# Moving the last four skip additions of GpSimd and the cast of the bits to later stages

**Trace summary.** The page is one execution under the profiler, slowest core; times in us unless marked ns, Lnnn a source line. Parts: engine busy times, 40 slices in busy tenths (PEclk is TensorE's granted clock), DMA queues, the critical chain, the costliest instruction groups (busy, mean ns, idle before and its releaser), DMA issues.

```text
span 625.6 us, 8640 instructions; the slowest of 8 cores (617.6 to 625.6 us)
## 1 busy us (share of the span) xinstructions
PE 558.9 (89%) x3297; PEld 379.9 (61%) x3297; DVE 533.0 (85%) x793; ACT 261.4 (42%) x292; POOL 259.2 (41%) x167
## 2 busy tenths in 40 slices
PE   1885799999999999997989998898999879888998
PEld 1552587787878878785657743344544445556665
DVE  2699599999998999998897349999889799899993
ACT  2655222232222222320423211114555658898981
POOL 1378986765676656730220100017667720300300
PEclk9999799999999999999899999998999979998999
DMA  6946069999786877871300500000000100000000
GB/s 198 260 115 120 2 82 135 124 102 116 109 100 120 80 109 89 102 82 21 80 1 2 186 0 1 1 0 2 0 1 1 48 20 2 2 3 1 1 19 18
DMA packets 24098, 38.37 MB, mean 61 GB/s; under 512 B 3605, under 2 KB 8469, under 8 KB 24058
## 3 DMA queue, kind: packets, MB, share of 16 engines
q1 hardware_dynamic: 24058, 37.83, 36.9%
HBM read 37.14 MB, written 0.69 MB: 60 GB/s over the span
## 4 chain that ended last, share of the span: by engine, by line
PE 27%; DVE 20%; issue 4%; ACT 1%; POOL 0%; DVEq 0%; ACTq 0%
PE psum L918 9%; DVE sb_work L1745 6%; PE psum L1594 2%; PE psum L1559 2%; PE psum L976 2%; PE psum L1548 2%; PE psum L945 2%; DVE sb_choice L1134 2%; PE psum L998 1%; DVE sb_x L1079 1%; PE psum L969 1%; DVE sb_stats L1085 1%; PE psum L1577 1%; DVE sb_work L1134 1%; DVE sb_v_top L1259 1%
## 5 line engine op out<-in xcount | busy, mean ns | idle before, releaser
L582 POOL TENSOR_TENSOR sb_region_c<-sb_region_a,sb_region_b 128x2048 f32<-128x2048 f32 x31 | 116.2, 3751 | 53.9 <-DVE sb_kv_low L639 53.3
L622 PE MATMUL psum<-sb_kv_high,sb_windows_high 128*128 128x512 f32 x320 | 125.9, 394 | 10.3 <-PEq L293 5.4
L918 PE MATMUL psum<-sb_region_d,sb_region_b 128*128 128x512 f32 x256 | 126.4, 619 | 3.3 <-DVE sb_work L1225 3.3
L571 ACT CAST sb_kv_high<-sb_region_c 128x2048 fp32r<-128x2048 f32 x31 | 59.1, 1908 | 162.7 <-PE psum L622 151.8
L622 PE MATMUL psum<-sb_kv_low,sb_windows_high 128*128 128x512 f32 x320 | 125.2, 391 | 0.0
L622 PE MATMUL psum<-sb_kv_high,sb_windows_low 128*128 128x512 f32 x320 | 125.0, 391 | 0.0
L1745 DVE TENSOR_SCALAR_CACHE_REDUCE sb_work<-psum,sb_small 128x1024 f32<-128x1024 f32 x64 | 79.7, 1276 | 1.9 <-PE psum L1548 1.4
L639 DVE TENSOR_TENSOR sb_kv_low<-sb_region_c,sb_kv_high 128x1792 fp32r<-128x1792 f32 x31 | 74.5, 2402 | 7.2 <-ACT sb_kv_high L571 7.2
L664 DVE TENSOR_TENSOR sb_region_c<-psum,sb_turned_ctx 128x2048 f32<-128x2048 f32 x31 | 71.0, 2291 | 7.5 <-PE psum L622 5.2
L622 PEld LDWEIGHTS psum<-sb_kv_high,sb_windows_high 128*128 128x128 f32 x320 | 60.4, 189 | 26.2 <-issue 13.8
L669 DVE TENSOR_REDUCE sb_region_a<-sb_region_c 128x256 f32<-128x2048 f32 x31 | 70.5, 2274 | 0.0
(11 more groups left out here) (248 smaller groups left out, 826.6 us busy)
## 6 DMA issues: line engine op xcount, KB each, us to landing
sb_windows_high<-k_parts SPq DMA_DIRECT2D x32, 256.0 KB, 6.2
sb_windows_low<-k_parts SPq DMA_DIRECT2D x32, 256.0 KB, 8.0
sb_x<-x SPq DMA_DIRECT2D x4, 1024.0 KB, 12.9
sb_region_c<-ctx SPq DMA_DIRECT2D x16, 256.0 KB, 7.5
sb_turned_ctx<-ctx_turned SPq DMA_DIRECT2D x32, 128.0 KB, 3.4
sb_region_d<-L_xattn_Wkv SPq DMA_DIRECT2D x4, 512.0 KB, 4.2
sb_keys<-L_ffn_weight SPq DMA_DIRECT2D x1, 1024.0 KB, 8.6
sb_x<-L_ffn_expert_w SPq DMA_DIRECT2D x1, 1024.0 KB
```

What stands on the lines that cost most here:

```text
L571: nc.scalar.copy(m.kv_high[:, u, :], m.kv[:, u, :]).then_inc(kv_high, 1)
L582: nc.gpsimd.tensor_tensor(four(m.kv[:, g % 2, :]), v[:, :, g, :].unsqueeze(2).to_broadcast(shape), c[:, :, g, :].unsqueeze(3).to_broadcast ...
L622: last = nc.tensor.matmul(m.psum[:, NC * u + lc, :], weights, rows[:, u, chunk], start=(mc == 0 and n == 0), stop=(mc == lc and n == len(p ...
L918: last = nc.tensor.matmul(out[:, u, :], cT[:, c, t, :], m.w_kv[:, c, column:column + D], start=(c == 0), stop=(c == NC - 1 and n < NT))
```

**Starting point.**

| | us |
|---|---|
| time, median of 3 runs (lowest to highest) | 625.24 (623.22 to 626.06) |
| profiled execution: its time | 627.58 |
| its span on the slowest core (6) | 625.6 |
| spans of the other cores | 617.6 to 622.6 |
| TensorE busy | 558.9 (89%) |
| VectorE busy | 533.0 (85%) |
| ScalarE busy | 261.4 (42%) |
| GpSimd busy | 259.2 (41%) |
| GpSimd's 16 skip additions (L420) | 24.7 |

**Task.**

```python
def _L0_xattn_ref(v, k, bias, x1, x2, num_heads):      # H = D // 8 groups of 8 rows
    kv = vr[:, :, :, None, :] * x2r[:, :, None, :, :]
    k_f = jnp.fft.rfft(k, n=fft_size)
    y = jnp.fft.irfft(jnp.fft.rfft(kv, n=fft_size) * k_f, n=fft_size)[..., :L]
    y = y + kv * skip
    out = jnp.einsum('bhijl,bhil->bhjl', y, x1r)
...
x = x + jnp.tanh(g_xattn[0]) * _L0_xattn_ref(_layernorm(x), L0_xattn_k, fside_S2_0, ctx_2048, ctx_2048, 8)
x = x + jnp.tanh(g_ffn[0]) * _L0_ffn_ref(_layernorm(x), ...)      # 16 experts, the top 128 tokens of each
x = x + jnp.tanh(g_xattn[1]) * _L1_xattn_ref(_layernorm(x), ctx_2048, ...)
x = x + jnp.tanh(g_ffn[1]) * _L1_ffn_ref(_layernorm(x), ...)
```

**Modification.** The last four skip additions (tiles 9, 11, 13 and 15) leave the first block; GpSimd makes them at the end of its part of the second block, from the same places of `skip_stage`. VectorE's cast of the first column of `bits` moves from the end of the first block to the start of the third.

```diff
@@ load_and_transpose
     TILES = [*range(0, NT, NQ), *range(1, NT, NQ)]
+    m.last_tiles = TILES[-GROUP:]
...
             dve.wait_ge(small_loaded, 16 * len(smalls))
-            nc.vector.tensor_copy(m.bits_f[:, :, 0], m.bits[:, 0:STEPS, 0]).then_inc(consts_ready, 1)
...
             for g in range(GROUPS):
-                for t in range(GROUP * g, GROUP * (g + 1)):
-                    skip_add(t)
+                if g + 1 < GROUPS:
+                    for t in range(GROUP * g, GROUP * (g + 1)):
+                        skip_add(t)
                 if g + 2 < GROUPS:
                     deviations(g + 2)
@@ convolve, gpsimd
                 split_last(g)
                 if g + 2 < NG:
                     form(g + 2)
+            for n, t in enumerate(m.last_tiles):
+                nc.gpsimd.tensor_tensor(m.x[:, t, :], m.x[:, t, :], m.skip_stage[:, n, :], ALU.add)
@@ mix_route_and_project, vector
         nc.vector.memset(m.v_top[:], 0.0).then_inc(v_step, 1)
+        nc.vector.tensor_copy(m.bits_f[:, :, 0], m.bits[:, 0:STEPS, 0])
         nc.vector.tensor_copy(m.cand[:, 0, :], m.bits[:, 0, :]).then_inc(cand_ready, 1)
```

**Effect.** The kernel needs nearly the same time, 0.38% less.

| | before | after |
|---|---|---|
| time, median of 20 runs each, us | 624.73 | 621.61 |
| ratio, 95% interval | | 0.9962 (0.9950 to 0.9973) |
| profiled execution, time | 627.58 | 620.88 |
| its span on the slowest core | 625.6 (core 6) | 618.9 (core 1) |
| VectorE's subtraction (L383, after L384) starts to first convolution matmul starts, all 8 cores | 6.75 to 6.79 | 4.07 to 4.10 |

What follows compares the result with a forecast made beforehand. The prediction took GpSimd, last engine at the first stage's barrier, to set when the convolution begins. A gain of 2.2 us and a return of 0 gave 625.2 - 2.2 = 623.0 us, between 620.9 and 625.0 us.

Steps and rivals of the forecast that it cites:

- GpSimd sets the end of the first block, not VectorE: First block's barrier: GpSimd's four additions end at 65.30 us, VectorE's last gate at 63.06 us; removing them gains 2.2 us.
- The first matmul follows the last engine by 0.5 us, and the windows aren't in the way: Convolution start: TensorE starts 0.50 us behind the last engine, near 63.6 us; its sequencer, not a DMA, ends its idling.
- VectorE's subtraction ahead of its last gates keeps its 2.69 us: End of first block: VectorE's 2.69 us subtraction stays, so its gate still ends at about 63.06 us.
- this same blocking at the convolution's end: Convolution: VectorE's subtraction of two SBUF operands grew from 2.30 to 3.59 us, seemingly waiting until GpSimd's operation is over.
- The whole convolution moves forward, and a faster TensorE clock in its first group is worth nothing: Convolution: all moves forward by 2.2 us; an earlier clock rise adds nothing, as the second group waited for VectorE's split.
- The additions cost nothing at the convolution's end: Convolution's end: four additions of about 1.3 us start after the split ending at 283.02 us, end near 288 us; return 0.
- The slower outcome of 628.1 us: Convolution's end: VectorE lacks slack from 285.31 us; additions holding its gates and reductions up for 5.1 us would give 628.1 us.
- The cast falls in VectorE's waiting time behind the barrier: After the convolution: the cast fits the 1.22 us VectorE waited ahead of its first addition of mixed rows at 297.51 us.

**Why the prediction was right, and the step that was too small.**

The prediction was 623.0 us from 625.2 us, a gain of 2.2 us, with a range of 620.9 to 625.0 us. The kernel took 621.61 us, from 624.73 us, inside the range and 1.4 us below the forecast, and the ratio gives a gain of 2.4 us (0.9962, interval 0.9950 to 0.9973). The main cause: GpSimd's last four additions were the last work of the first block, and a barrier stands behind it. Without them the first matmul of the convolution came 2.68 us earlier on each of the eight cores: it starts 4.07 instead of 6.75 us behind the start of VectorE's last subtraction of the block. Below, this is called the distance. All that follows came earlier with it, as the convolution (223.8 and 224.0 us at the median core) and the rest of the program (329.4 us both times) kept their lengths within 0.3 us.

- *GpSimd sets the end of the first block, not VectorE.* Right. With the cast alone moved the distance stayed at 6.75 us; with the four additions alone moved it was 4.15 us.
- *The first matmul follows the last engine by 0.5 us, and the windows aren't in the way.* Right: it came 0.47 us behind VectorE's gates, and what ended TensorE's wait was again its sequencer at the barrier.
- *VectorE's subtraction ahead of its last gates keeps its 2.69 us.* This is the step that failed. It took 2.27 us, so the start of the convolution moved by 2.68 us and not by 2.2 us. Its 2.69 us held a wait: it reads two SBUF operands, and an addition on GpSimd was running when it started. With one of the four additions kept in the first block, ended 3.5 us ahead of VectorE's last gate, the subtraction took 2.69 us again and the distance was 4.48 to 4.49 us. The prediction used this same blocking at the convolution's end and read the row of 2.69 us as undisturbed. The cast was read the same way, though nothing in the forecast's sum hangs on it: its 1.13 us were 0.15 us in the same place without additions beside it. The Trainium skill, in "SBUF — State Buffer", section "Who interferes with whom", states that a VectorE instruction with two SBUF inputs contends with a GpSimd instruction that reads SBUF, and that the ports they share are an exclusive lock, so that the second to come blocks. The 2.69 and 2.27 us agree, and so does the addition that started behind the subtraction and took 3.31 us where an undisturbed one took 1.25 us.
- *The whole convolution moves forward, and a faster TensorE clock in its first group is worth nothing.* Right. On the slowest core the first group lasted 9.25 us to the start of the second before, and 9.27 us after (65.58 to 74.85 us); in both a wait for VectorE's subtraction ended ahead of the second (0.59 and 0.58 us). On two cores after the change the granted clock stayed at 2.4 GHz through the whole group, and it lasted 9.29 and 9.26 us all the same, with 2.21 and 2.18 us of that wait. The lowest core's convolution was 223.66 us before and 223.61 us after.
- *The additions cost nothing at the convolution's end.* Right, and for the reason given. Four took 6.82 us and three, with one kept in the first block, 5.57 us: 1.25 us for each by that difference, and 1.82 us (6.82 - 4 x 1.25) in which the first waited for VectorE's subtraction, which was already running. VectorE's following operations read PSUM or reduce one operand, and took 2.27 and 2.29 us with additions beside them and without. With the four additions left out altogether, the stretch from the start of the first of these operations to the start of the fourth lasted the same 7.01 us. The slower outcome of 628.1 us that the prediction named needed those operations to be held up.
- *The cast falls in VectorE's waiting time behind the barrier.* Right: 0.11 us there.

The trace's 2.68 us lie inside the interval of the measured gain (1.7 to 3.1 us); the interval doesn't tell them from the 2.2 us of the prediction. The additions' share as a ratio of its own stays open: the kernel with them alone moved had 620.16 and 621.72 us as the lowest times of its two runs, below the 623.11 us that was the lowest before, but there is no interval for it.

**What to carry to other kernels.**

Where a block ends in a barrier, list when each engine finishes: the gain of taking work off the last one is the distance to the second last, here 2.2 us of the 7.4 us that the additions took. Then ask which durations of that second engine hold a wait for the first, since they shrink too (2.69 to 2.27 us, and 1.13 to 0.15 us). The last engine's own durations can hold waits too: only about 5.0 of the 7.4 us were additions, and one of them took 3.31 us behind VectorE's subtraction. Put the moved work where its engine is idle and its neighbour's operations don't share with it, and check the one operation that is already running when it arrives.

**What the hardware showed that was not expected.**

A cast of 128x15 elements took 1.13 us beside GpSimd's additions, 0.15 us in the same place without them, and 0.11 us behind the next barrier. Its single operand did not spare it, while reductions of 128x2048 from SBUF on the same engine kept 2.27 us beside additions.

TensorE's clock also behaved in another way than thought: the shorter wait at the barrier did not simply spare the convolution its slow spell. Below are the slowest cores before (core 6) and after (core 1), in stretches of 4 us. The granted clock is the third number from the end, as a share of 2.4 GHz, ahead of the DMA share and GB/s; in front stand the busy times of TensorE, its weight loads, VectorE, ScalarE and GpSimd:

```profile
57.00:61.00 4.00, 2.85 (x8) 1.01 (x8) 4.00 (x5) 1.50 (x4) 3.12 (x2) 1.00 0.28 65
61.00:65.00 4.00, 0.00 (x0) 0.00 (x0) 3.11 (x4) 0.00 (x0) 4.00 (x3) 0.67 0.00 0
65.00:69.00 4.00, 3.21 (x8) 2.56 (x9) 0.00 (x0) 0.00 (x0) 3.67 (x2) 0.50 0.00 0
69.00:73.00 4.00, 4.00 (x19) 3.31 (x18) 1.69 (x1) 1.91 (x1) 4.00 (x3) 0.97 0.00 0
```

```profile
57.00:61.00 4.00, 3.44 (x14) 1.41 (x12) 3.39 (x5) 3.98 (x8) 2.05 (x2) 1.00 0.30 94
61.00:65.00 4.00, 1.61 (x4) 0.30 (x2) 4.00 (x4) 0.00 (x0) 0.00 (x0) 1.00 0.00 0
65.00:69.00 4.00, 3.42 (x11) 2.82 (x12) 0.10 (x1) 0.00 (x0) 3.58 (x1) 0.76 0.00 0
69.00:73.00 4.00, 4.00 (x16) 3.14 (x16) 1.90 (x1) 1.90 (x1) 4.00 (x3) 0.81 0.00 0
```

Before, the clock fell to its lower level (1.2 of 2.4 GHz) during the wait of 5.43 us and rose in the first group; the first matmul took 0.76 or 0.77 us on all eight cores. After, with a wait of 2.75 us, core 1's clock was still at 2.4 GHz when the first matmul started at 65.58 us (0.47 us), then fell for some microseconds inside the group, and rose again. The eight cores differ here: on five the clock fell inside the group as on core 1, on core 5 it fell during the wait (first matmul 0.76 us), and on cores 0 and 3 it stayed at 2.4 GHz throughout (granted clock 1.00 in every stretch from 57 to 89 us). Core 0 after the change, first matmuls of the first and of the second group:

```profile
63.48 0.47 PE L627 MATMUL psum<-sb_kv_high,sb_windows_high 128*128 128x512 f32 x1 [2.75 <-PEq L294]
...
72.77 0.47 PE L627 MATMUL psum<-sb_kv_high,sb_windows_high 128*128 128x512 f32 x1 [2.21 <-DVE sb_kv_low L644]
```

It made no difference here, as VectorE set the start of the second group on every core: 9.21 to 9.29 us behind the first matmul on all eight, whatever the clock did. On core 0 TensorE had its 30 matmuls done sooner and waited 2.21 us, where core 1 waited 0.58 us.
